# Cross attention a chunk deeper, with one stretch of fp32 matmuls a slot, in a decoder block

### What does this kernel compute?

```python
x = x + self_attention(_layernorm(x))
x = x + cross_attention(_layernorm(x), ctx, mask)   # where the change acts
x = x + ffn(_layernorm(x))                          # x: 32 sequences of 64 tokens, 512 wide

def cross_attention(hidden, states, mask, Wq, Wk, Wv, Wo, q_norm_w, k_norm_w):   # 32 heads, 8 kv heads, 128 wide
    q = rmsnorm(hidden @ Wq.T, q_norm_w)            # per head
    k = rmsnorm(states @ Wk.T, k_norm_w)            # 4 query heads share a kv head
    v = states @ Wv.T
    probs = softmax(q @ k.T / sqrt(128) + mask)     # fp32
    return (probs @ v) @ Wo.T
```

### Which lines change?

The cross attention pipeline is one chunk deeper: slot k projects chunk k+3, takes scores of k+1, probability transposes and values of k, transposes of keys and queries of k+2, and the output product of k. In a slot all fp32 matmuls come in one stretch, ahead of all split ones. The first tile of transposed queries goes to bank `y[0]` instead of `pt`. The fill of the pipeline moves into the end of self attention, and the last group, which overlaps the FFN, has a new order. The weight work of a group moves to its slot 0: output pieces 4 and 5 of the group itself (before: 10 and 11 of the next group in slot 3) and pieces 6 to 9 of the next group (before in slot 1). The low parts of 4 to 7 are made on GpSimd and those of 8 and 9 on VectorE, in either kernel inside the groups' loop.

The core of the diff (the last group's orders and parts of the fill left out):

```diff
 C_KV, C_Q, C_KT, C_QT = 0, 1, 3, 4
-FFN = ("ln0 ln1 ln2 ln3 lat00 lat01 up00 up01 latt0 ln4 ln5 lat10 lat11 up02 up03 ln6 ln7 latt1 "
+EARLY = {name: n for n, name in enumerate(
+    ["lx5", "lx6", (1, C_KV), (1, C_Q), (1, C_Q + 1), (0, C_KT), (0, C_QT), (2, C_KV), (1, C_KT), (1, C_QT),
+     (2, C_Q), (2, C_Q + 1), "lx7"])}
+FFN = ("ln0 ln1 ln2 lat00 lat01 ln3 up00 up01 latt0 ln4 ln5 lat10 lat11 up02 up03 ln6 ln7 latt1 "
...
                 first = Place(2, half, 0)
                 project_chunk_kv(first, 0)
+                project_chunk_q(first, 0)
+                second_norm(5)
+                second_norm(6)
+                project_chunk_kv(first, 1)
+                project_chunk_q(first, 1)
+                transpose_chunk(first, 0)
                 project_out(at, NT - 1, NT)
-                project_chunk_q(first, 0)
-                for i in range(NT - 3, NT):
-                    second_norm(i)
+                project_chunk_kv(first, 2)
+                scores2(first, 0)
+                transpose_chunk(first, 1)
+                project_chunk_q(first, 2)
+                second_norm(7)
 
             def transpose_chunk(place, k):
                 at = place.at
                 pe.wait_ge(qk_nrm.sem, at(qk_nrm, k + 1))
-                to = acc_bank(at, USES * k + C_KT)
+                to = acc_bank(*use(place, k, C_KT))
                 for t in range(2):
                     ins = nc.tensor.transpose(to[:, t * P:(t + 1) * P], kv[:, 2 * (k % CHUNKS) + t, 0:P], ident[:])
                 ins.then_inc(acc_rdy.sem, 1)
 
+                pe.wait_ge(y_free.sem, at(y_free, max(2 * k - 5, -1)))
                 for h in range(REP):
-                    ins = nc.tensor.transpose(pt[:, h * P:(h + 1) * P], qraw[:, 2 * (k % 2), h], ident[:])
+                    ins = nc.tensor.transpose(y[0][:, h * P:(h + 1) * P], qraw[:, 2 * (k % 2), h], ident[:])
                 ins.then_inc(qt_rdy.sem, 1)
-                transpose_tile(at, USES * k + C_QT, qraw[:, 2 * (k % 2) + 1].rearrange("p h d -> p (h d)"))
+                transpose_tile(*use(place, k, C_QT), qraw[:, 2 * (k % 2) + 1].rearrange("p h d -> p (h d)"))
 
...
-            def outputs(place, k, t):
+
+            def outputs(place, k, t, queries):
                 if t == 0 and k % CHUNKS == 0:
                     pieces_split(place, 5)
+                if t == 0:
+                    pe.wait_ge(qt_done.sem, place.at(qt_done, queries))
                 project_out(place.at, 2 * k + t, k + 1)
 
-            def slot(place, k, front=True, mid=True, back=True):
-                if front:
-                    project_chunk_kv(place, k + 2)
-                if mid:
-                    scores2(place, k + 1)
-                if front:
-                    project_chunk_q(place, k + 2)
-                if back:
-                    outputs(place, k, 0)
-                if mid:
-                    transpose_probs(place.at, k + 1, (k + 1) % PRING)
-                if back:
-                    outputs(place, k, 1)
-                if mid:
-                    values2(place, k + 1)
-                if front:
-                    transpose_chunk(place, k + 2)
+            def slot(place, k):
+                scores2(place, k + 1)
+                transpose_probs(place.at, k, k % PRING)
+                transpose_chunk(place, k + 2)
+                values2(place, k)
+                project_chunk_kv(place, k + 3)
+                project_chunk_q(place, k + 3)
+                outputs(place, k, 0, k + 3)
+                outputs(place, k, 1, k + 3)
 
             def cross_attention(half):
-                place = Place(2, half, 0)
-                transpose_chunk(place, 0)
-                slot(place, -1, back=False)
                 with pe.Fori(0, NG - 1) as turn:
...
             def out_weights(place, n):
-                act.wait_ge(y_rdy.sem, place.at(y_rdy, NT * (n // 6)))
+                act.wait_ge(y_rdy.sem, place.at(y_rdy, 0))
                 split_piece(place, n)
 
-            def slot(place, k, front=True, mid=True, next_group=True):
+            def slot(place, k, next_group=True):
                 at = place.at
-                if front:
-                    keys_and_values(place, k + 2)
-                if next_group and k == 1:
-                    act.wait_ge(acc_rdy.sem, at(acc_rdy, USES * 3 + C_KV + 1))
+                evacuate_probs(at, k, k % 2)
+                transposed_chunk(place, k + 2)
+                outputs_hi(at, k)
+                exps(at, k + 1, (k + 1) % PRING)
+                if k == 0:
+
+                    out_weights(place, 4)
+                    out_weights(place, 5)
+                keys_and_values(place, k + 3)
+                if next_group and k == 0:
                     split_piece(place, 6)
                     split_piece(place, 7)
-                if mid:
-                    exps(at, k + 1, (k + 1) % PRING)
-                if front:
-                    queries(place, k + 2, 0)
-                    queries(place, k + 2, 1)
-                if next_group and k == 1:
-                    act.wait_ge(acc_rdy.sem, at(acc_rdy, USES * 3 + C_Q + 2))
+                queries(place, k + 3, 0)
+                queries(place, k + 3, 1)
+                if next_group and k == 0:
                     split_piece(place, 8)
-                if mid:
-                    evacuate_probs(at, k + 1, (k + 1) % 2)
-                if next_group and k == 1:
                     split_piece(place, 9)
-                if front:
-                    transposed_chunk(at, k + 2)
-                if next_group and k == 3:
-                    out_weights(place, 10)
-                    out_weights(place, 11)
-                if mid:
-                    outputs_hi(at, k + 1)
 
             def cross_attention(half):
-                place = Place(2, half, 0)
-                out_weights(place, 4)
-                transposed_chunk(place.at, 0)
-                out_weights(place, 5)
-                slot(place, -1)
                 with act.Fori(0, NG - 1) as turn:
...
-            def query_weights_lo(place, n):
+            def weights_lo(place, n):
+
+                dve.wait_ge(w_lo_done, place.piece(n)[1])
                 dve.wait_ge(w_hi_done, place.piece(n)[1] + 1)
                 high, width = piece_target(place.stage, n, 0)
                 low, _ = piece_target(place.stage, n, 1)
                 rest(low, stage[:, place.slot(n), 0:width], high).then_inc(w_lo_done, 1)
 
-            def slot(place, k, front=True, mid=True, back=True, next_group=True):
+            def slot(place, k):
                 at = place.at
-                if mid:
-                    add_and_max(at, k + 1, (k + 1) % PRING)
-                if front:
-                    key_squares(place, k + 2)
-                if mid:
-                    sums(at, k + 1, (k + 1) % PRING)
-                if front:
-                    query_squares(place, k + 2, 0)
-                    query_squares(place, k + 2, 1)
-                    variance(at, k + 2)
-                if back:
-                    update_x(at, 2 * k)
-                if front:
-                    scale_chunk(at, k + 2)
-                if back:
-                    update_x(at, 2 * k + 1)
-                if next_group and k == 1:
-                    query_weights_lo(place, 8)
-                    query_weights_lo(place, 9)
-                if mid:
-                    outputs_lo(at, k + 1)
+                add_and_max(at, k + 1, (k + 1) % PRING)
+                outputs_lo(at, k)
+                sums(at, k + 1, (k + 1) % PRING)
+                key_squares(place, k + 3)
+                query_squares(place, k + 3, 0)
+                query_squares(place, k + 3, 1)
+                variance(at, k + 3)
+                update_x(at, 2 * k)
+                scale_chunk(at, k + 3)
+                update_x(at, 2 * k + 1)
+                if k == 0:
+                    weights_lo(place, 8)
+                    weights_lo(place, 9)
 
             def cross_attention(half):
-                place = Place(2, half, 0)
-                slot(place, -1, back=False)
                 with dve.Fori(0, NG - 1) as turn:
...
-            def slot(place, k, front=True, mid=True, next_group=True):
+                first = Place(2, half, 0)
+                norm_rsqrt(first.at, 0)
+                norm_rsqrt(first.at, 1)
+                layernorm_rstd(at, NT, 7)
+                subtract_max(first.at, 0, 0)
+                normalise_probs(first.at, 0, 0)
+                norm_rsqrt(first.at, 2)
+
+            def slot(place, k, next_group=True):
                 at = place.at
-                if next_group and k == 1:
+                subtract_max(at, k + 1, (k + 1) % PRING)
+                if k == 0:
+
+                    pool.wait_ge(w_lo_done, place.piece(4)[1])
+                    split_piece(place, 4)
+                    split_piece(place, 5)
+                normalise_probs(at, k + 1, (k + 1) % PRING)
```

(201 more changed lines are left out.)

### What did one profiled run look like?

One profiled execution on the slowest core, in us unless ns is written; L12 is line 12 of the kernel. 1 busy time (PEld: TensorE's weight loads), 2 busy tenths in 40 slices (PEclk: granted clock), 3 DMA queues, 4 the chain that ended last, 5 costly groups with the idle time before them and its releaser, 6 DMA issues.

```text
span 1763.0 us, 29565 instructions
## 1 busy us (share of the span) xinstructions
PE 1686.5 (96%) x11352; PEld 1385.4 (79%) x11352; DVE 945.2 (54%) x1657; ACT 744.7 (42%) x1332; POOL 656.5 (37%) x511
## 2 busy tenths in 40 slices
PE   6899899999999999989978989999999999999898
PEld 5566788888888888878965567888888888887797
DVE  4488354554544545574545873554545545447643
ACT  2575344444444444431226743444444444444221
POOL 3496323233243332470125852333232332435500
PEclk9999899999999999999999998999999999999999
DMA  4110011010110101121121100110110201111000
GB/s 162 60 43 1 19 43 38 21 59 18 42 42 24 54 18 48 48 72 36 49 68 52 31 1 19 43 59 18 42 40 19 59 18 42 42 38 57 21 19 24
DMA packets 25871, 70.92 MB, mean 40 GB/s; under 512 B 3152, under 2 KB 3152, under 8 KB 25808
## 3 DMA queue, kind: packets, MB, share of 16 engines
q1 hardware_dynamic: 25808, 70.05, 12.8%
HBM read 65.85 MB, written 4.19 MB: 40 GB/s over the span
## 4 chain that ended last, share of the span: by engine, by line
PE 85%; DVE 8%; POOL 3%; ACT 2%; issue 2%; DMA 1%; POOLq 0%; SPq 0%; DVEq 0%; ACTq 0%
PE acc L394 14%; PE acc L396 13%; PE acc L395 13%; PE y L394 9%; PE y L396 8%; PE y L395 8%; PE sc L657 4%; PE ot L671 4%; PE pt L435 2%; PE acc L412 2%; PE sc L574 2%; PE pt L641 2%; PE acc L637 1%; DVE xn_lo L1163 1%; DVE w_lo L1163 1%
## 5 line engine op out<-in xcount | busy, mean ns | idle before, releaser
L1604 POOL TENSOR_TENSOR prob<-prob,pmax 128x512 f32<-128x512 f32 x128 | 133.4, 1043 | 363.9 <-DVE pmax L1205 363.5
L1591 POOL TENSOR_TENSOR w_lo<-stage,w_hi 128x1024 fp32r<-128x1024 f32 (+1 forms) x88 | 171.5, 1958 | 258.7 <-ACT w_hi L825 258.7
L394 PE MATMUL acc<-w_hi,xn_hi 128*128 128x512 f32 (+1 forms) x576 | 228.4, 397 | 11.2 <-DVE xn_lo L1163 11.2
L394 PE MATMUL y<-w_hi 128*128 128x512 f32 x576 | 236.7, 411 | 0.9 <-issue 0.9
L396 PE MATMUL y<-w_hi,w_lo 128*128 128x512 f32 x576 | 225.6, 392 | 0.0
L395 PE MATMUL y<-w_lo,w_hi 128*128 128x512 f32 x576 | 224.6, 390 | 0.0
L396 PE MATMUL acc<-w_hi,xn_lo 128*128 128x512 f32 (+1 forms) x576 | 220.9, 384 | 0.0
L395 PE MATMUL acc<-w_lo,xn_hi 128*128 128x512 f32 (+1 forms) x576 | 220.6, 383 | 0.0
L1163 DVE TENSOR_TENSOR w_lo<-ot,w_hi 128x1024 fp32r<-128x1024 f32 (+1 forms) x80 | 89.4, 1118 | 190.2 <-ACT w_hi L1024 189.9
L1610 POOL TENSOR_TENSOR prob<-prob,prec 128x512 f32<-128x512 f32 x128 | 147.8, 1155 | 89.4 <-DVE prec L1213 89.4
L1595 POOL TENSOR_TENSOR qkrs<-qkve,mhalf 128x10 f32<-128x10 f32 x64 | 125.0, 1953 | 149.5 <-DVE qkve L1297 149.5
(11 more groups left out here) (132 smaller groups left out, 3658.2 us busy)
## 6 DMA issues: line engine op xcount, KB each, us to landing
stage<-in_w_cross SPq DMA_DIRECT2D x64, 512.0 KB, 3.6
stage<-in_w_cross SPq DMA_DIRECT2D x32, 256.0 KB, 2.9
stage<-in_w_ffn SPq DMA_DIRECT2D x16, 512.0 KB, 3.5
x<-in_x SPq DMA_DIRECT2D x8, 512.0 KB, 3.9
stage<-in_w_self SPq DMA_DIRECT2D x8, 512.0 KB, 4.4
kt<-in_ctx SPq DMA_DIRECT2D x16, 256.0 KB, 2.7
out_x<-x SPq DMA_DIRECT2D x16, 256.0 KB, 2.0
stage<-in_w_self SPq DMA_DIRECT2D x4, 256.0 KB, 3.3
```

What stands on the lines that cost most here:

```text
L394: nc.tensor.matmul(target, l_hi, r_hi, start=first, stop=False)
L1591: nc.gpsimd.tensor_tensor(low, stage[:, place.slot(n), 0:width], high.bitcast(F32), ALU.subtract).then_inc(w_lo_done, 1)
L1604: nc.gpsimd.tensor_tensor(pr, pr, spread(pmax[:, buffer, :], 8, SEQ), ALU.subtract).then_inc(s_sub.sem, 1)
```

### What were the times without the change?

| what | value |
|---|---|
| median of 3 runs | 1762.97 us |
| profiled execution: own time, span | 1764.76 us, 1763.0 us |
| TensorE busy in the span | 1686.5 us, 96% |
| VectorE, ScalarE, GpSimd busy | 54%, 42%, 37% |
| TensorE in the chain of waits that ended last | 85% |
| split matmuls of 512 columns in a run: from start to start | 0.227 us |
| split matmuls of 256 columns in a run: from start to start | 0.12 us |
| low part of a weight piece on GpSimd (two widths), mean | 1.96 us |
| power of the norms, 128x10 on GpSimd, mean | 1.95 us |
| 256 KB weight piece, from issue to landing | 2.9 us |

### What happened to the run time?

The edit hardly moved the run time (-0.31%).

| | before | after |
|---|---|---|
| median of 7 runs each, us | 1764.38 (1762.72 to 1766.25) | 1758.67 (1757.14 to 1758.97) |
| ratio, 95% interval | | 0.9969 [0.9959, 0.9978] |
| profiled execution: own time, span, us | 1764.76, 1763.0 | 1758.76, 1757.0 |
| one slot of cross attention, us | 17.85 | 17.79 |

The account below looks back on a forecast made before the run. TensorE alone was taken to bound cross attention. From 1763 us, 22 saved by one fp32 stretch, 9 given back by late pieces and 1 for fill and last group made 1751; predicted 1750 us, between 1737 and 1765.

Parts of the forecast that it names:

- What bounds the kernel: In cross attention TensorE alone sets the time, busy 50.00 us of 50; only shortening or stalling its stream moves the end.
- One stretch should keep a third, so about 0.35 us a slot is saved: Cross attention slot: edges of three fp32 stretches cost 0.53 us; one stretch saves about 0.35, over 64 slots 22 us.
- "0.35" for four transposes: Cross attention slot before: the probability transposes' fp32 stretch, measured by starts, was taken as 0.35 us.
- the sum of a slot: Cross attention slot: split matmuls 13.76 us plus fp32 stretches 1.08, 0.35, 1.06 and 1.07, together 17.3 us.
- The late chunk in a group's first slot: Slot 0 of a group: piece 7 delays the scaled chunk about 0.7 us past TensorE's need; 14 groups lose 9 us.
- The longer fill and the reordered last group: Pipeline fill and last group of cross attention: cost or gain little, 1 us in all, added to the time.
- The way to the other side: Late piece chains, splits 5 and 7, 2 us later than estimated: 14 groups lose about 38 us, total about 1780 us.

### Why the prediction missed the size

Forecast were 1750 us, between 1737 and 1765: 22 us saved by the one stretch of fp32 matmuls, 9 us lost to late weight pieces, 1 us lost in filling and last group. The direction was right (faster) and the measured 1758.67 us lies in the range, but the gain was 5.7 us where 13 had been forecast. The main cause of the outcome: gathering the fp32 matmuls in one stretch shortened a slot only from 17.85 to 17.79 us, 3.6 us in the 54 undisturbed slots and 4.3 us if all 64 gained as much; and the new order of the last group hid a collision between GpSimd and VectorE that took back 4 to 6 us.

- **What bounds the kernel.** In the loop of cross attention TensorE alone, busy 50.00 us of 50: right before and after.
- **"One stretch should keep a third, so about 0.35 us a slot is saved", 22 us in all.** This step failed; the saving was 0.067 us a slot. The prediction took 0.53 us a slot as the price of three equal stretches, and the inside of a stretch as free. By the timelines the overhead is 0.43 us before and 0.36 after, in two parts. Changes of the array shape, to and from the 128x64 scores and the 64x128 values, cost 0.24 us a slot in both orders: 0.08 to 0.10 us on the way in and 0.01 to 0.06 on the way out, whether the neighbour is a split matmul or a transpose. With both made 128x128 these edges vanished. There are four a slot before and after. The Trainium skill, TensorEngine Tiling (Array Packing), Key Properties, states that changing the tiling mode drains TensorE; the traces agree in that time is lost at each change, at these prices. The other part, leaving fp32 for split matmuls, fell only from 0.19 to 0.12 us. With the probability transposes alone put back between the output products the slot was 17.86 us again, so that this one edge, 0.07 us, is the slot's whole gain.
- **"0.35" for four transposes.** A term too small: the sum of a slot priced them by their distance to the next split matmul; inside a stretch they take 0.44 us. The distance to a following split matmul is shorter, and the split matmul pays it back. This is why a lone stretch looked dearer than it was.
- **The late chunk in a group's first slot, 9 us given back.** GpSimd has four weight pieces there, and the scaled chunk was to come 0.7 us after TensorE wants it. The chain was right link by link: ScalarE waited 3.07 us for the fourth of them (piece 7), and the power and scaling followed. But its end came 0.43 us ahead of TensorE, not 0.7 us behind. Every slot of the loop took 17.79 us, so nothing was given back. An estimate of a margin of half a microsecond over a chain of eight operations could not carry a charge of 9 us.
- **"The longer fill and the reordered last group cost or gain little, 1 us in all."** This was sized the wrong way. Filling and last group together gained 0.4 us in one half and 1.8 us in the other, and hid a larger gain: with ScalarE's copy of the transposed probabilities moved ahead of two weight pieces in the last group the kernel took 1753.09 us, 5.6 us less than the changed kernel (4.3 us if each is set against the kernel before of its own rounds, 1763.13 and 1764.38 us). In the changed kernel GpSimd's subtraction started at 1593.25 us and VectorE's scaling of the keys at 1593.32; the scaling took 2.62 us instead of 0.43, and TensorE later waited 2.27 us for the normalisation queued behind it. Behind that wait the granted clock was 1.2 GHz for 6.8 us in the first half and 3.4 us in the second; without the collision it stayed at 2.4 GHz, and the last group was 4.3 and 2.4 us shorter.
- **The way to the other side**, 2 us more of lateness in each group, by the output weights too, and 1780 us in all, did not come: no loop slot was disturbed.
- **Two small slips of the sum.** 48 x 0.227 + 24 x 0.12 is 13.78 us, not 13.76, and 14 groups at 0.7 us are 9.8 us, not 9; neither matters beside the terms above.

That the forecast for the total would have been nearly met by the kernel with the collision removed (1753 against 1750 us) is chance: 22 us of saving and 9 us of loss were both not there.

What stays open is how much of the remaining difference in filling is the deeper pipeline and how much the granted clock. Between the last values of self attention and the third scores TensorE spent 13.7 and 10.2 us at 1.2 GHz before, and 3.4 us in each half after; the two kernels do different work there, and no run separates them. Open too is why the stretch behind the first half's cross attention was at 1.2 GHz for 17.1 us after the change and 10.2 before. The new places of the weight pieces in the loop were not tried alone; in neither kernel do they disturb a slot.

### What carries over to other kernels?

Before pricing a regrouping of matmuls, list the shape of each neighbour: gathering instructions of one data type leaves the changes of array shape among them as they were (here 0.24 of 0.43 us a slot), and a price per edge must be read from start to start on both sides of it, against the same instruction deep inside a stretch. A charge for lateness needs the two times that meet, not their difference from two estimates. When work of VectorE or GpSimd moves, look in the new trace at the longest duration of each instruction beside its median: here one at six times its median was a collision, and a small move on a third engine removed it. Price a wait of TensorE by the granted clock behind it as well as by its own length.

### What did the runs show of the hardware that was not expected?

- VectorE's 128x256 multiplication of two tensors, 0.43 us, took 2.62 us when a GpSimd subtraction of 128x1024 (2.40 us) had started 0.07 us earlier; its end, 1595.94, lies 0.29 us behind the end of GpSimd's. The Trainium skill, SBUF — State Buffer, section "SBUF: two separate sides", states that a VectorE operation with two SBUF inputs and a GpSimd operation that reads SBUF share a pair of ports as an exclusive lock, held for the whole instruction by whichever starts first. The trace agrees: the scaling reads two tiles of SBUF, while VectorE's sum of squares, which reads one, took its usual 0.42 us in the middle of two such subtractions (started at 571.69, the subtractions run from 570.02 for 4.76 us).
- Sixteen fp32 score matmuls of 128x64 by 64 columns take 1.08 us, the same products as eight of 128x128 1.73 us: with the wide ones the kernel took 1790.9 us. The narrow shape costs two changes of shape and is still much the cheaper.
- A wait of TensorE of 2.27 us in the last group was followed by 6.8 us (first half) and 3.4 us (second half) at a granted clock of 1.2 GHz; a wait of 0.83 us at the same place was followed by none.
